# Weighted values of attention: two key tiles in every other q tile, in place of one key tile in each of eight

**Profile.** One profiled execution on the slowest core, in us unless ns is written; L12 is line 12 of the kernel. 1 busy time (PEld: TensorE's weight loads), 2 busy tenths in 40 slices (PEclk: granted clock), 3 DMA queues, 4 the chain that ended last, 5 costly groups with the idle time before them and its releaser, 6 DMA issues. The chain is left out here.

```text
span 2116.7 us, 44956 instructions
## 1 busy us (share of the span) xinstructions
PE 2086.6 (99%) x14482; PEld 1135.1 (54%) x14482; DVE 1495.1 (71%) x2467; ACT 1248.2 (59%) x2199; POOL 257.3 (12%) x547
## 2 busy tenths in 40 slices
PE   8999999999999999999999999799999999999999
PEld 5455546666666666666666666444444444444444
DVE  5655549888888988888898898565454555645442
ACT  4333349988898898888889889433222232323221
POOL 1100001211211121121112112100000000000000
PEclk9999999999999999999999999899999999999999
DMA  7766574333333333433333333354333333434200
GB/s 213 202 170 168 142 219 140 104 102 123 109 103 109 121 105 103 127 103 103 113 119 103 105 124 92 113 188 143 120 124 119 123 130 103 159 106 132 79 20 20
DMA packets 261813, 259.41 MB, mean 123 GB/s; under 512 B 152272, under 2 KB 202576, under 8 KB 261712
## 3 DMA queue, kind: packets, MB, share of 16 engines
q1 hardware_dynamic: 241744, 213.62, 32.8%
q0 software_dynamic: 20032, 45.30, 7.1%
HBM read 216.20 MB, written 42.47 MB: 122 GB/s over the span
## 5 line engine op out<-in xcount | busy, mean ns | idle before, releaser
L879 DVE CUSTOM_DVE_ANT_0 biased<-ps_attend,skew 128x1024 f32<-128x1024 f32 x512 | 626.4, 1224 | 110.1 <-PE ps_attend L975 71.3
L916 ACT ACTIVATE probs<-biased,neg_max 128x1024 f32<-128x1024 f32 x512 | 588.9, 1150 | 110.5 <-DVE neg_max L879 106.0
L992 PEld LDWEIGHTS ps_attend<-exchange,probs 128*128 128x128 f32 x4096 | 479.9, 141 | 103.0 <-ACT probs_T L929 3.6
L992 PE MATMUL ps_attend<-exchange,probs 128*128 128x128 f32 x4096 | 533.2, 273 | 1.2 <-ACT probs_T L929 1.0
L1173 ACT ACTIVATE hidden<-ps_feed,b1T 128x512 f32<-128x512 f32 x128 | 88.0, 687 | 506.3 <-PE ps_feed L1345 506.2
L1345 PE MATMUL ps_feed<-xT,w_cut 128*128 128x512 f16 x1536 | 349.8, 379 | 1.4 <-DVE xT L1235 1.4
L1355 PE MATMUL ps_feed<-w_cut,h_cut 128*128 128x512 f16 x1536 | 350.9, 379 | 0.0
L955 PE MATMUL ps_attend<-probs_T,v_head 128*32 128x256 f32 x4096 | 326.2, 390 | 0.2 <-DVE o_head L868 0.2
L929 ACT COPY probs_T<-ps_attend 128x512 f32<-128x512 f32 x576 | 319.1, 565 | 1.5 <-PE ps_attend L992 1.5
L975 PE MATMUL ps_attend<-k_parts,q_parts 128*128 128x512 f16 x1024 | 311.3, 386 | 4.4 <-issue 3.7
L895 DVE COPY probs_T<-ps_attend 128x512 f32<-128x512 f32 x448 | 304.5, 680 | 2.1 <-PE ps_attend L992 2.1
(11 more groups left out here) (92 smaller groups left out, 1554.2 us busy)
## 6 DMA issues: line engine op xcount, KB each, us to landing
weights_in<-in_w SPq DMA_DIRECT2D x128, 512.0 KB, 4.2
skew<-rel_scratch SPq DMA_DIRECT2D x64, 960.0 KB, 4.8
q_parts<-q_scratch SPq DMA_DIRECT2D x128, 128.0 KB, 2.7
k_parts<-k_scratch SPq DMA_DIRECT2D x128, 128.0 KB, 2.8
c_in<-in_ctx SPq DMA_DIRECT2D x8, 1024.0 KB, 6.5
x_in<-in_x POOLq DMA_DIRECT2D x8, 1024.0 KB, 8.0
k_scratch<-qk_cut SPq DMA_DIRECT2D x32, 256.0 KB, 3.2
v_scratch<-v_out SPq DMA_DIRECT2D x32, 256.0 KB, 4.4
```

The source lines that it names most:

```text
L879: dve.tensor_tensor_reduce(out=biased[:, t % 4], in0=ps[:, 2 * (t % 2):2 * (t % 2) + 2].rearrange("p b k -> p (b k)"), in1=skew[:, p, at:a ...
L916: act.activation(probs[:, unit % 4], biased[:, unit % 4], ACT.Exp, bias=neg_max[:, col:col + 1], scale=-1.0, accum_out=row_sum[:, par, uni ...
L992: ins = pe.transpose(bank[:, k * P:(k + 1) * P], probs[:, (t - LAG) % 4, kt * P:(kt + 1) * P], exchange[:])
```

**Old kernel.**

| What | us |
|---|---|
| median of three runs | 2119.29 |
| the profiled execution, device time | 2118.3 |
| its span | 2116.7 |
| TensorE matmuls busy | 2086.6 (99%) |
| VectorE busy | 1495.1 (71%) |
| ScalarE busy | 1248.2 (59%) |
| scores L975, x1024, mean of one | 311.3, 0.386 |
| transposes L992, x4096, mean of one | 533.2, 0.273 |
| values L955, x4096, mean of one | 326.2, 0.390 |
| bias and maximum L879 (VectorE), x512, mean of one | 626.4, 1.224 |
| exponential L916 (ScalarE), x512, mean of one | 588.9, 1.150 |
| copies of transposes L895 (VectorE), x448, mean of one | 304.5, 0.680 |
| copies of transposes L929 (ScalarE), x576, mean of one | 319.1, 0.565 |

**Task.**

```python
scores = jnp.einsum('bhqd,bhkd->bhqk', query, key_) / jnp.sqrt(jnp.float32(D_K))
scores = scores + rel_bias.transpose(2, 0, 1)[None]
scores = jnp.where(mask, scores, -1000000000.0)
attn = jax.nn.softmax(scores, axis=-1)
x = jnp.einsum('bhqk,bhkd->bhqd', attn, value)
...
```

**Patch.** The tables that say which key tile's values are made in which step now hold pairs: key tiles 0 and 1 at t=4, 2 and 3 at t=6, then 4 and 5 at t=0 and 6 and 7 at t=2 of the next head. Before, key tiles 0 to 4 stood at t=3 to t=7 and 5 to 7 at t=0 to t=2. The four steps t=1, 3, 5 and 7 have no values. The order of key tiles, the bank and the matmuls are the same.

```diff
@@ -701,8 +701,8 @@
-    VALUES_NEXT = {t: t - LAG for t in range(LAG, QT)}
-    VALUES_AFTER = {t: QT - LAG + t for t in range(LAG)}
+    VALUES_NEXT = {4: (0, 1), 6: (2, 3)}
+    VALUES_AFTER = {0: (4, 5), 2: (6, 7)}
@@ -1003,9 +1003,11 @@
                     if t in VALUES_NEXT and real(n, 1):
-                        weighted_values(i if p == 1 else i - 1, 1 - p, n, VALUES_NEXT[t])
+                        for kt in VALUES_NEXT[t]:
+                            weighted_values(i if p == 1 else i - 1, 1 - p, n, kt)
                     if t in VALUES_AFTER and real(n, 2):
-                        weighted_values(i - 1, p, n, VALUES_AFTER[t])
+                        for kt in VALUES_AFTER[t]:
+                            weighted_values(i - 1, p, n, kt)
```

**Forecast.** TensorE was taken to bound the attention stage; 0.72 us a head saved over 64 heads, 46 us, less some 10 us for late reads, gave 2083 us, range 2068 to 2110.

**Outcome.** The edit hardly moved the run time (-0.48%).

The changed kernel takes 2108.26 us (median of five runs, 2107.53 to 2110.98) against 2119.29 us before (five runs, 2117.16 to 2121.62). The ratio is 0.9952 with a 95% interval of 0.9937 to 0.9966: faster by 11 us, or half a per cent. The profiled execution has a span of 2106.4 us, against 2116.7.

What follows compares the result with a forecast made beforehand.

Steps and rivals of the forecast that it cites:

- 46 us saved: Attention stage, TensorE: 4 pairs a head x 0.18 = 0.72 us out of a 16.08 us period, over 64 heads 46 us.
- TensorE sets the pace, and that it pays to go in and out of the 32-column matmuls: Attention stage: TensorE busy 200.00 of 200 us; entry and exit of the values each cost about 0.09 us beyond streaming.
- 10 us taken off for late reads and for the extra items: Late short ScalarE or VectorE reads, above all around t=3 and t=5, cost 0.1 to 0.2 us a head, some 10 us.
- two score slots and three transpose banks should carry that: Buffers suffice for alternating steps of about 1.5 us and 2.35 us against a VectorE step of about 1.9.
- a step without values at about 1.5 us: Attention steps alternate: about 1.5 us without values, 2.35 us with two key tiles.
- VectorE and ScalarE are fast enough on average, the alternation being harmless: Attention stage: both busy about 179 of 200 us; VectorE's 1.06 us wait a period has room for the 0.72 us gain.
- The strongest way to a slower kernel: TensorE meets unread banks in short steps, VectorE starves in long ones: 0.3 us lost per pair, 2150 us; slower 0.11.
- key tile 0's early wait: Key tile 0's wait for the copies and the head's output moves from t=3 to t=4 and gets looser; no size given.

**Why the prediction was wrong.**

**The main cause.** Putting two key tiles' values together saves TensorE 0.24 us each time, four times for each of 64 heads, 61 us in all; but about 50 of these were given back at two points of every head, where a small matmul item (the reciprocals' `sums` at t=3, their `spread` at t=5) was left alone in a step without values: by the lengths of the steps about 20 us in the items' own cost on TensorE, and about 31 us in waits for a transpose bank right behind them. With nothing changed but these two items moved into the neighbouring steps that have values, the kernel took 2067.04 us in place of 2108.26.

The prediction added up 46 us saved less 10 lost, 2083 us; measured were 61 less 50, 2108.26 us. The measured time is near the forecast only because the two errors go opposite ways: the forecast saving of 46 us with a loss of 50 would have been a slower kernel, about 2123 us.

**That TensorE sets the pace, and that it pays to go in and out of the 32-column matmuls: right, a little undersized.** The forecast was 0.18 us for a pair, from the gaps ahead of the values (0.20 us where two transposes start 0.11 apart) and behind them (0.33 where a pass takes 0.24). The kernel after shows 3.72 us for two steps against 3.96: 0.24. Of this 0.09 is the entry (0.88 us from the first transpose to what follows in a step without values, 0.97 before) and 0.13 the second key tile, which takes no exit of its own (1.01 us for two, 1.14 before); the rest is rounding. The exit was the part put too low. One pair alone, far from the items, took 2104.25 us against 2116.78, 12.5 us, where 0.24 x 64 would be 15. The Trainium skill, "TensorEngine Tiling (Array Packing)", section Tiling Modes, Key Properties, says that a change of tiling mode, not merely of tile, drains TensorE; the trace agrees, since the gaps stand at the changes between 128 and 32 columns and not between the two key tiles of a pair, whose passes follow each other every 0.22 to 0.24 us, as the two passes of one key tile do.

**The term that failed: 10 us taken off for late reads and for the extra items.** The prediction took off 0.1 to 0.2 us a head for reads of ScalarE or VectorE that come late around the two items. The loss was about 0.8 us a head, some 50 us, in two parts.

- *The items' own cost*, about 0.32 us a head. `sums` uses 16 columns of the array. Before the change it stood right ahead of the values and added 0.02 us to its step; now it stands between transposes and scores and adds 0.24: it starts 0.97 us after the first transpose, as values do, where scores would start after 0.88, and the scores follow 0.15 behind it. `spread` uses 16 rows and all columns; it added 0.21 before and 0.31 now. The prediction spoke of the two as places where reads come late and did not count them as work of TensorE that has an entry and an exit of its own.
- *Waits for a transpose bank*, about 0.48 us a head. Groups of four transposes and items take the three banks in turn. In the step behind an item, each group of transposes gets the bank that the matching group had one step before. With the values gone, that earlier step takes 1.56 and 1.63 us in place of 2.00 and 2.19, and TensorE was back at the bank while ScalarE (t=4, 2.60 us in place of 2.40) or VectorE (t=6, 2.68 in place of 2.40) had not yet copied it out. With the items placed ahead of the transposes in the same short steps, so that this one-step turn spans a long step, these waits vanished from the trace and the kernel took 2083.23 us.

So the step "two score slots and three transpose banks should carry that" held for the score slots, and for the banks in every step but the two behind the items. The prediction had also put a step without values at about 1.5 us. From the kernel before it would have been shorter: a step of 1.98 us, less 0.57 for a key tile and less 0.09 for the entry, is 1.32, and 1.32 us was measured where no item stands. So the banks had less time than it reckoned with.

**That VectorE and ScalarE are fast enough on average, the alternation being harmless: right.** With the items moved, the same alternation of 1.32 us and 2.40 to 2.61 us steps ran at 2067.04 us, and TensorE was busy 200.00 of 200 us. The strongest way to a slower kernel that the prediction named was that TensorE runs into banks not yet read and VectorE starves, so that each pair loses 0.3 us against what it saves. Its first half, the banks, came true at two of the four pairs: set against the 0.24 that a pair saves, those beside the items lost 0.42 and 0.38 us, of which 0.20 and 0.28 were waits for a bank. The other two pairs lost nothing.

**That moving key tile 0's early wait from t=3 to t=4 is looser: right, but no gain of this change.** In the kernel before the wait was met already: VectorE had read the head before out of the values' bank at 708.47, and the values started at 708.82. In a kernel whose TensorE is faster it does bind. With the pairs at t=3, 5, 7 and 1 the items stood beside values, but key tile 0 was back at t=3: the kernel took 2086.28 us, and its step t=3 2.88 us, where the step with `sums` takes 2.57 in the kernel with the items moved. The values there waited 0.20 us for VectorE to read the head before out of their bank.

**What stays open.** Moved into a long step, `sums` cost 0.17 us where it had cost 0.02 in its old place; no run took this apart. Nor was one made that takes the items' own cost away with the bank waits left in, so the split of 0.32 and 0.48 rests on the lengths of steps in the trace, borne out for the waits by the run with the items ahead. The run with the items moved takes away both at once, and the items' own cost only in part (0.38 us a head are left, 0.23 before the change).

**What to carry to other kernels.**

Where one engine's saving is counted per switch between kinds of work, list every instruction that switches, the small ones too: grouping the large kind can leave a small one alone that was free in its old company. When work is taken out of some steps of a fixed rotation of buffers, measure the shortest time from the use of a buffer to its next use in those steps, not the average, and look first at the places where an extra item shifts the rotation. A pair that sits in the wrong place can turn its gain into a loss of like size: here one pair alone cost 8 us beside an item and gained 12.5 far from both.

**What the runs showed of the hardware that was not expected.**

- A float16 matmul of 16 columns cost 0.02 us in its step ahead of 32-column matmuls (in the kernel before and with one pair far from the items), and 0.24 us when 128-column work stood on both sides. The Trainium skill, "TensorEngine Tiling (Array Packing)", section Tiling Modes, Available Configurations, has 128 rows by 32 columns as its narrowest tiling of all rows, by which both would run in one mode; that agrees with the 0.02. With the items moved the same matmul cost 0.17 us ahead of 32-column matmuls, and why stays open.
- The item of 16 rows and 128 columns cost 0.21 us ahead of values, in the kernel before and with the items moved, so standing beside the values did not make it free as it did the narrow one; alone it cost 0.31. The same section of the Trainium skill lists 32 rows by 128 columns as a configuration of its own, which would make that two changes of mode.
- Weight loads of the second key tile of a pair run while the first streams: in the kernel after eight loads start from 702.38, four from 702.63 and four from 702.84, within a group of matmuls that lasts from 702.38 to 703.45. At a change between 128 and 32 columns the load and its matmul start together (702.38 both, and 703.38 and 703.39 for the scores behind); where scores follow transposes directly, the load starts 0.11 us ahead of its matmul (700.88 and 700.99).
